# k's depthwise convolution as TensorE products with diagonal tap matrices instead of VectorE multiply-adds

## The diff under test

k's convolution becomes, for each of eight groups, four products accumulated in a PSUM bank: a 128x128 matrix with one tap's weights on its diagonal times PBk shifted by the tap. ScalarE writes the sixteen matrices (CWk) as copies of the identity scaled by the weights, four after each of its first four silus of k, and applies silu from PSUM into kT. TensorE does the 32 products after k's projections and ahead of the first groups of v. VectorE's multiply-adds are gone; its copy of gtok and its first two scans follow one another directly. CWk lies in the end of the space of DG.

```diff
+        CWk = at("CWk", [P, KC, TAPS, P], at_k - size([P, NB, LAST, LAST]))
+        assert size([P, KC, TAPS, P]) <= size([P, NB, LAST, LAST])
...
 # TensorE
+            for c in range(KC):
+                pe.wait_ge(S("ck_set"), (c + 1) * TAPS)
+                for hf in (0, 1):
+                    g = 2 * c + hf
+                    pe.wait_ge(S("pk_ev"), max(g + 1, min(2 * KC, g + 5)))
+                    if g >= 4:
+                        pe.wait_ge(S("ck_act"), g - 3)
+                    for j in range(TAPS):
+                        last = mm(PS[4 + g % 4][:, 0:HALF], CWk[:, c, j, :], PBk[:, c, hf * HB:(hf + 1) * HB, j:j + T], j == 0, j == TAPS - 1)
+                    last.then_inc(S("ck_pe"), 1)
             values_and_queries(range(V_FIRST))
-            pe.wait_ge(S("post_act"), 1)
-            pe.wait_ge(S("pk_ev"), 2 * KC)
+            pe.wait_ge(S("ck_act"), 2 * KC)
             for b in range(B):
...
 # ScalarE
-            def convolved_k(c):
-                act.wait_ge(S("cv_done"), c + 1)
-                return act.activation(kT[:, c], kT[:, c], ACT.Silu)
+            def convolved_k(g):
+                c, hf = g // 2, g % 2
+                act.wait_ge(S("ck_pe"), g + 1)
+                act.activation(kT[:, c, hf * HB:(hf + 1) * HB, :],
+                               PS[4 + g % 4][:, 0:HALF].rearrange("p (b t) -> p b t", b=HB), ACT.Silu).then_inc(S("ck_act"), 1)
...
-            for c in range(KC):
-                silu_of_k(2 * c)
-                silu_of_k(2 * c + 1)
-                if c >= 1:
-                    convolved_k(c - 1)
+            for g in range(2 * KC):
+                silu_of_k(g)
+                if g < KC:
+                    for j in range(TAPS):
+                        act.activation(CWk[:, g, j, :], ident[:], ACT.Copy, scale=w_conv[:, 0, g, j:j + 1]).then_inc(S("ck_set"), 1)
+            for g in range(2 * KC):
+                convolved_k(g)
             values_and_queries(range(V_FIRST))
-            convolved_k(KC - 1).then_inc(S("post_act"), 1)
...
 # VectorE
-            for c in range(KC):
-                dve.wait_ge(S("pk_ev"), 2 * c + 2)
-                own(ts(kT[:, c], PBk[:, c, :, 0:T], w_conv[:, 0, c, 0:1], None, ALU.mult))
-                for j in range(1, TAPS):
-                    last = stt(kT[:, c], PBk[:, c, :, j:j + T], w_conv[:, 0, c, j:j + 1], kT[:, c], ALU.mult, ALU.add)
-                    if j < TAPS - 1:
-                        own(last)
-                last.then_inc(S("cv_done"), 1)
-                if c == 0:
-                    dve.wait_ge(S("gtok_pe"), 1)
-                    dve.tensor_copy(gtok[:], PS[1][0:T, 0:B * 32].rearrange("t (b g) -> t b g", b=B)).then_inc(S("gtok_ev"), 1)
-                if c == 1:
-                    decays(0)
+            dve.wait_ge(S("gtok_pe"), 1)
+            dve.tensor_copy(gtok[:], PS[1][0:T, 0:B * 32].rearrange("t (b g) -> t b g", b=B)).then_inc(S("gtok_ev"), 1)
+            decays(0)
             decays(1)
```

## The program it belongs to

```python
def _depthwise_conv_silu(x, w, n):
    pad = K // 2                                     # K = 4 taps
    y = jax.lax.conv_general_dilated(x.transpose(0, 2, 1), w, window_strides=(1,), padding=[(pad, pad)],
                                     dimension_numbers=('NCH', 'OIH', 'NCH'), feature_group_count=x.shape[-1])
    y = y[..., :n]
    return jax.nn.silu(y).transpose(0, 2, 1)

q = _l2norm(_depthwise_conv_silu(jax.nn.silu(x @ Wq.T + bq), conv_q, n_))
k = _l2norm(_depthwise_conv_silu(jax.nn.silu(x @ Wk.T + bk), conv_k, n_))
v = _depthwise_conv_silu(jax.nn.silu(x @ Wv.T + bv), conv_v, n_)
a = jax.nn.sigmoid(x @ Wa.T + ba)
bgate = jax.nn.sigmoid(x @ Wb.T + bb)

def step(S, inp):                                    # scanned over the 100 tokens
    ...
    Sk = jnp.einsum('bhde,bhe->bhd', S, kt)
    S_new = at * S - at * bt * outer_Sk_k + bt * outer_v_k
    ot = jnp.einsum('bhd,bhde->bhe', qt, S_new)
```

## The kernel as it stood

| | |
|---|---|
| time, median of 3 | 1002.4 us (1001.46 to 1006.13) |
| the profiled execution's own time | 1005.65 us, span 1003.9 us |
| mean granted TensorE clock | 0.895 |
| busy: PE / PEld / DVE / ACT / POOL | 87% / 66% / 51% / 34% / 27% |
| instructions: PE / PEld / DVE / ACT / POOL | 5712 / 5712 / 896 / 544 / 373 |
| chain that ended last: PE / DVE / DMA / issue / POOL / ACT | 54% / 14% / 13% / 6% / 6% / 5% |

### Its profile

One profiled execution on the slowest core, in us unless ns is written; L12 is line 12 of the kernel. 1 busy time (PEld: TensorE's weight loads), 2 busy tenths in 40 slices (PEclk: granted clock), 3 DMA queues, 4 the chain that ended last, 5 costly groups with the idle time before them and its releaser, 6 DMA issues.

```text
span 1003.9 us, 15256 instructions
## 1 busy us (share of the span) xinstructions
PE 870.1 (87%) x5712; PEld 667.4 (66%) x5712; DVE 513.8 (51%) x896; ACT 340.6 (34%) x544; POOL 268.6 (27%) x373
## 2 busy tenths in 40 slices
PE   5977779568799988998518899999999999999995
PEld 2544445346555555555218789989989899998884
DVE  4688649701335445444577772372373722247381
ACT  3351011611223233223437651351353511135351
POOL 0332609825012012210333222112213221122221
PEclk9998789765787789879858999999999999999998
DMA  6706889524334355442439882182183821128260
GB/s 195 262 35 176 203 187 387 148 89 137 101 100 148 117 189 178 124 147 87 162 120 319 293 294 82 55 278 96 48 281 106 283 95 32 32 61 282 90 208 23
DMA packets 84242, 156.81 MB, mean 156 GB/s; under 512 B 20607, under 2 KB 53375, under 8 KB 84187
## 3 DMA queue, kind: packets, MB, share of 16 engines
q1 hardware_dynamic: 76794, 140.95, 44.2%
q0 software_dynamic: 5936, 14.95, 4.7%
q10 hardware_dynamic: 1456, 0.18, 0.2%
HBM read 125.49 MB, written 33.45 MB: 158 GB/s over the span
## 4 chain that ended last, share of the span: by engine, by line
PE 54%; DVE 14%; DMA 13%; issue 6%; POOL 6%; ACT 5%; SPq 1%; POOLq 0%; DVEq 0%; ACTq 0%
PE PS L549 49%; DMA ST<-in_GU 6%; DVE GWL L1158 3%; POOL MI L466 2%; ACT GWH L944 2%; POOL TT L464 2%; DMA Ed<-EB 2%; DVE BB L1113 2%; DMA XG<-XGd 1%; DMA out<-YS,g_idx 1%; DVE kT L1086 1%; PE PS L810 1%; DVE EB L1079 1%; PE PS L744 1%; DVE EE L1231 1%
## 5 line engine op out<-in xcount | busy, mean ns | idle before, releaser
L549 PE MATMUL PS<-GWH,XTH 128*128 128x384 f32 (+1 forms) x576 | 190.1, 330 | 3.7 <-issue 2.2
L549 PE MATMUL PS<-GWH,XTL 128*128 128x384 f32 (+1 forms) x576 | 186.3, 323 | 0.0
L549 PE MATMUL PS<-GWL,XTH 128*128 128x384 f32 (+1 forms) x576 | 186.0, 323 | 0.0
L549 PEld LDWEIGHTS PS<-GWH,XTH 128*128 128x128 f32 x576 | 109.4, 190 | 7.5 <-issue 7.1
L1158 DVE TENSOR_TENSOR GWL<-ST,GWH 128x1536 fp32r<-128x1536 f32 (+1 forms) x64 | 101.9, 1622 | 16.6 <-ACT GWH L944 16.0
L549 PEld LDWEIGHTS PS<-GWL,XTH 128*128 128x128 f32 x576 | 109.4, 190 | 0.4
L549 PEld LDWEIGHTS PS<-GWH,XTL 128*128 128x128 f32 x576 | 109.2, 190 | 0.0
L1283 DVE TENSOR_TENSOR HH<-HH,PS 128x384 f32<-128x384 f32 x72 | 37.3, 518 | 127.2 <-ACT HH L1010 126.3
L1010 ACT ACTIVATE HH<-PS 128x384 f32<-128x384 f32 x72 | 33.3, 462 | 186.2 <-PE PS L549 181.0
L944 ACT ACTIVATE GWH<-ST 128x1536 fp32r<-128x1536 f32 (+1 forms) x64 | 86.6, 1379 | 20.6 <-DMA ST<-in_GU 20.3
L539 POOL DMA_INDIRECT out<-YS,g_idx x18 | 28.3, 1573 | 235.0 <-DVE YS L1294 235.0
(11 more groups left out here) (219 smaller groups left out, 1422.1 us busy)
## 6 DMA issues: line engine op xcount, KB each, us to landing
ST<-in_GU SPq DMA_DIRECT2D x48, 768.0 KB, 6.8
ST<-in_DN SPq DMA_DIRECT2D x24, 768.0 KB, 6.1
XGd<-ZR SPq DMA_DIRECT2D x38, 390.0 KB, 12.2
CT<-in_ctxT SPq DMA_DIRECT2D x8, 1444.0 KB, 7.4
CN<-in_ctx SPq DMA_DIRECT2D x8, 1280.0 KB
ST<-in_GU SPq DMA_DIRECT2D x16, 512.0 KB, 5.2
EB<-Ad SPq DMA_DIRECT2D x8, 625.0 KB
Ed<-EB SPq DMA_DIRECT2D x8, 625.0 KB
```

The source lines that it names most:

```text
L549: return pe.matmul(o, l, r, start=start, stop=stop)
```

## Measured

Slower: a run takes 1.7% more time than it did.

| | before | after |
|---|---|---|
| time, median | 1002.4 us (1001.5 to 1006.1, 4 runs) | 1020.6 us (1017.7 to 1023.1, 4 runs) |
| profiled execution, span | 1003.9 us | 1019.5 us |
| mean granted clock | 0.895 | 0.899 |
| busy PE / DVE / ACT / POOL | 870 / 514 / 341 / 269 us | 890 / 493 / 346 / 266 us |

The ratio is 1.0174, 95% interval 1.0136 to 1.0211: slower by 1.7%, inside the predicted range. VectorE lost 20.4 us of busy time, TensorE gained 19.4.

What follows compares the result with a forecast made beforehand. Bound by the way from k's projections to the products of k with itself that open the loop; transposes 18.3 us later, a little regained, so Kt's copy 16.7 us later: 1002.4 + 16.7 = 1019.1 us, range 1011 to 1025.

Steps and rivals of the forecast that it cites:

- The price of the products: On TensorE ahead of v's groups: 32 products (64 instructions) take 21.66 us, as v's convolution of the same form did.
- ScalarE's writing of the sixteen matrices: On ScalarE, in gaps between its silus: priced at nothing.
- v's groups lose their cover: On TensorE between k's projections and transposes: v's four groups, 10.91 us, hidden behind VectorE's work before, now delay the transposes.
- What comes back: At the first copy of Kt: with VectorE free, its lag behind the transposes' start falls from 2.35 to 0.7 us.
- the step from 81.3: At the first copy of Kt: forecast to start at 81.3 us instead of 64.63, 16.7 us later.
- No slack behind: From Kt through squares, loop and last diagonal blocks to the solve: one chain, with no slack to take up the delay.
- the strongest case for the other side: Overlapping waits and a loop less held by transfers give back 12 us, ending near 1007; chance of faster 0.02.
- The 16.7 us of the sum: Whole kernel: the delay of the first copy of Kt, 16.7 us, added to 1002.4 to give 1019.1 us.

## Review

### Why the prediction was right

**What decided the time.** The loss arose in TensorE's queue: 21.66 us of new products now stand ahead of v's first groups (10.91 us) and of the transposes of k, and only 3.35 us of idle time had been there to take them up. Between k's projections and the first copy of Kt, TensorE and VectorE worked side by side in the kernel before: VectorE convolved k while TensorE did four groups of v's projections. The change gave VectorE's part to TensorE, which was the engine that had work of its own there. Its products take 21.66 us and nothing of them runs beside the projections, since they stand in the same queue, while VectorE had begun its first of four chunks at 32.1 us, amid k's projections, as the timeline of the kernel before shows:

```profile
32.09 0.64 DVE L1084 TENSOR_SCALAR kT<-PBk,w_conv 128x800 f32<-128x800 f32 x1 [5.56 <-ACT PBk L867]
...
58.09 3.22 DVE L1086 SCALAR_TENSOR_TENSOR kT<-PBk,w_conv,kT 128x800 f32<-128x800 f32 x3
```

The first copy of Kt moved from 64.63 to 80.51 us, 15.9 us, and the spans of the two traces differ by 15.6. With the 32 products added to the kernel before and VectorE's convolution left in, the kernel took 1021.0 us against 1020.6 for the change and 1001.8 for the kernel before on its chip. So the products on TensorE make the loss whether or not VectorE is relieved.

**The price of the products.** The prediction took it from v's convolution, which has the same form: 64 instructions in 21.66 us. The new ones took 21.66 us. ScalarE's writing of the sixteen matrices was put at nothing: the products began at 47.63 us, right behind the projections, and with all sixteen matrices but only eight products the copy of Kt came 2.1 us later than in the kernel before, which bounds what the matrices can cost. The Trainium skill, FP8 and Floating Point Precision, section TensorE Precision Notes, says that true FP32 goes through the array in four passes. Four times 400 columns at the higher level of the clock, 2.4 GHz, would by that rule be 0.667 us a product (an estimate from that page); this trace agrees with 21.66 / 32 = 0.677 us at a granted clock of 1.00.

**v's groups lose their cover.** The prediction said that the 10.91 us of v's groups had been hidden behind VectorE and would now be added. Moving these groups behind the transposes brought 10.6 us in the changed kernel (ratios to before of 1.0068 against 1.0174; 9.5 us at the copy of Kt) and nothing in the kernel before (1.0005), where TensorE just idled longer. The Trainium skill, TensorE: Matmul & The Clock Gate, section Step-by-step: what each phase is for, says that matmuls stay in program order and only weight loads are pulled ahead; the trace agrees, with transposes at 79.88 us whose last input (the silu of 69.33 us, 0.50 long) had been there for 10 us.

**What comes back.** The prediction counted 1.6 us, as the first copy no longer waits for a scan, and put it 0.7 us behind its transposes, at 81.3 us. It started at 80.51, 0.63 us behind them. The rest of the step from 81.3 is small change: the block began at 47.63 instead of 48.0, and the transposes followed 32.25 us behind its start instead of 32.6. The size was right, but the reason given, that VectorE is free, was not. With the 32 products added and VectorE's convolution kept, the copy also came 0.68 us behind its transposes (82.50 against 81.82), and VectorE had then waited 17.8 us for them. The wait for the scan goes because the transposes are late, not because VectorE has less to do.

**No slack behind.** The loop took 59.1 us from its first scaling to its last in both kernels (73.95 to 133.05, 89.85 to 148.91), still held by stores of decays of 8.4 to 10.6 us. That answers the strongest case for the other side, a loop that shrinks because VectorE and GpSimd have run ahead. They had (GpSimd waited 39.8 us ahead of its next product for the decays, at 96.72 us), and the stores did not go faster: in the chain of the kernel before two of them took 8.5 and 9.6 us. Up to the solve 0.8 us came back.

**Size.** 1019 was forecast, 1020.6 measured, well inside the range of 1011 to 1025. What stays open is the 2 us or so between the shift in the traces (15.1 to 15.9 us) and the ratio of 1.0174 (17.4 us, interval 13.6 to 21.1); the interval covers it. The 16.7 us of the sum lie between the two measures; agreement to 1 or 2 us is more than the interval can confirm.

**What the products cost without v's groups in the way.** With v's groups moved behind the transposes, the changed form still lost 0.7%: the copy of Kt came at 71.05 us, 6.4 us later than in the kernel before. TensorE's convolution, 21.66 us from the end of k's projections, is longer than what VectorE left exposed behind them, about 13.3 us (48.0 to the end of its last multiply-add at 61.3 us, with 0.9 us of a scan at the start of it). That is 8.4 us, of which the copy's vanished wait for a scan takes back 1.7.

### What to carry to other kernels

Work that moves to another engine is priced by what that engine does at that moment, not by the busy time that it frees: follow the receiver's queue to the next instruction that somebody waits for, and add what had been hidden there. Here the engine that worked in chunks beside the producer exposed only its last chunks, 13.3 us; the same work on the producer's own engine was exposed in full, 21.7 us. And when a block is put ahead of work that is not urgent, try the urgent consumer in between: here one constant gave back 10 of 17 us.

### What the runs showed of the hardware that was not expected

VectorE's multiply-adds have two lengths in the kernel before, by what GpSimd does. The chain of waits of the kernel before:

```profile
51.80 1.06 DVE kT L1086
...
52.89 3.54 DVE kT L1086
...
56.46 1.05 DVE kT L1086
```

and GpSimd's timeline beside it:

```profile
51.86 3.72 POOL L438 TENSOR_TENSOR DI<-gtok,ident 100x1600 f32<-100x1600 f32 x1
```

The same instruction of 128x800 took 1.05 us alone and 3.54 when it started in the midst of GpSimd's, and ended 0.85 us after GpSimd's did (56.43 against 55.58). That fits an instruction that waits and then runs at its usual pace, rather than one that runs slowly throughout. The one at 51.80 us had begun just before GpSimd's and kept its 1.06 us, while GpSimd's took 3.72 us, against 2.86 at 64.80 us. The Trainium skill, SBUF — State Buffer, section Who interferes with whom, says that a VectorE instruction with two inputs in SBUF contends with a GpSimd instruction that reads SBUF, and calls the ports that the two share an exclusive lock; this trace agrees. In the changed kernel the multiply-adds and their waits are gone. One scan of VectorE still overlaps GpSimd there and takes 6.07 us at 35.13, against 3.46 for the next one. The kernel is no faster for it, as VectorE was not what the transposes waited for any more.
